# Dense and gathered token tiles in a two-stage expert layer: two and two with plain fp32 products, in place of three and one with split fp32r products

## What was changed

All four tiles of a stage are now two dense and two gathered ones. The first stage gathers tiles 0 and 1, the second tiles 2 and 1. The weights and activations are no longer split: the query, score, down and up products are single fp32 products of the raw values. The 32 down steps are taken two at a time, and so are their silu and gate multiplications. There are 8 batches of gates a stage instead of 12, held in one pair of PSUM banks. The gathered rows are 66 a stage instead of 33; of these POOL adds some to the residual, after ACT scaled them, and DVE adds the others in PSUM. The products with the residual's factor 0.5 are folded into the gates and shares. The weight pairs have 8 buffers with no staging and no store of remainders, the gathered rows 10 buffers instead of 5. The diff is cut to its core, and most removed lines are left out.

```diff
+TILES = [(0, 1, 2, 3), (2, 1, 0, 3)]
+ND = 2
+DT = ND * P
+SEARCH = (0, 2, 3, 1)
...
+DUOS = STEPS // 2
+NWP = 8
+NROW = 10
+NTMP = 4
...
+GATES_AT = [[5, 6, 7, 8, 10, 11, 12, 13], [5, 6, 7, 8, 10, 11, 12, 13]]
+DVE_GATES_FROM = 12
+
+
+BESIDE = [[0, 0, 0, 2, 3, 4, 4, 4], [0, 0, 1, 2, 3, 4, 4, 4]]
+DOWN_PICKS = [sum(b) for b in BESIDE]
+LAG = 2
+
+LEFT = 12
...
+def pool_adds(s, k):
+
+    return k < DOWN_PICKS[s] or k % 4 == 0 and k < 56
...
+        w = sb("w", [P, NWP, 2, D])
+        rows = sb("rows", [P, NROW, 2 * D])
+        xT = sb("xT", [P, KC, TOK])
+        qT = sb("qT", [P, HEADS, TOK])
+        uT = sb("uT", [P, 2, D])
...
+                if p >= NWP:
+                    sp.wait_ge(used, p - NWP + 1)
+                sp.dma_start(w[:, p % NWP, :, :], weights_d[p % STEPS].rearrange("p (j d) -> p j d", j=2)).then_inc(w_in[p % NWP], 16)
...
+            def row_add(n):
+
+                s, k = divmod(n, ALL_PICKS)
+                if not pool_adds(s, k):
+                    return
+                t = TILES[s][k // PICKS]
+                pool.wait_ge(scaled, rows_scaled(n))
+                if rows_scaled(n) > 1:
+                    pool.wait_ge(added_pool, rows_scaled(n) - 1)
+                pool.tensor_tensor(xres[:, t, :], xres[:, t, :], rows[:, n % NROW, D:2 * D], ALU.add).then_inc(added_pool, 1)
...
+                if pool_adds(s, k):
+                    act.wait_ge(weighted, n + 1)
+                    row = rows[:, n % NROW, D:2 * D]
+                    act.activation(row, row, ACT.Copy, scale=hval[:, 2, k:k + 1]).then_inc(scaled, 1)
...
+            def x_up(s, g):
+
+                if g == 0:
+                    act.wait_ge(best_c, searched(s, 2))
+                else:
+                    act.wait_ge(best_c, searched(s, 1))
+                act.copy(K[:, X_BANK[g], :], xs[:, TILES[s][g], :]).then_inc(xs_up, 1)
...
+                dve.scalar_tensor_tensor(out=products[:, n % 2, :], in0=rows[:, n % NROW, 0:D], scalar=1.0, in1=K[:, X_BANK[g], :],
+                                         op0=ALU.mult, op1=ALU.mult, accum_out=hval[:, 0, k:k + 1]).then_inc(projected, 1)
...
+            def step(s, k):
+
+                if k < ALL_PICKS:
+                    project(s, k)
+                if k >= LAG:
+                    add(s, k - LAG)
...
+            search(0, 0)
+            dve.wait_ge(const_c, 8)
+            merge_all(0, 0)
+            search(0, 2)
+            merge_all(0, 2)
...
+                    if n % NB == 0:
+                        blocks_hot(s, n // NB)
+                    hots(s, n)
+                    if n == 0:
+                        search(s, 3)
+                    elif n == 1:
+                        merge_all(s, 3, 0, 5)
+                    elif n == 2:
+                        merge_all(s, 3, 5)
+                    if s:
+                        if n == 3:
+                            branch_sum(1)
+                            statistics(1, "ffn", 1)
+                        elif n == 4:
+                            normalise(1, "ffn", 1)
                     if n:
+                        gates_mult(s, n - 1)
+                    for k in beside(s, n):
+                        step(s, k)
+                gates_mult(s, BATCHES - 1)
+                for i in range(DVE_GATES_FROM, DUOS):
                     gate(s, i)
+                search(s, 1)
+                merge_all(s, 1)
+                for k in range(DOWN_PICKS[s], ALL_PICKS + LAG - (LEFT + LAG if s == 0 else 0)):
+                    step(s, k)
+                    if s == 0:
+                        if k == PICKS + LAG - 1:
+                            take_gathered(0, 0)
+                            statistics(1, "pre", 0)
+                        elif k == PICKS + LAG:
+                            normalise(1, "pre", 0)
+                        elif k == PICKS + LAG + 3:
+                            branch_sum(0)
+                            statistics(1, "ffn", 0)
+                        elif k == PICKS + LAG + 4:
+                            normalise(1, "ffn", 0)
+                    elif k == PICKS + LAG - 1:
+                        take_gathered(1, 2)
...
+                left = ALL_PICKS - LEFT
+                take_dense(0, 2)
+                statistics(1, "pre", 2)
+                take_dense(0, 3)
+                statistics(1, "pre", 3)
+                normalise(1, "pre", 2)
+                normalise(1, "pre", 3)
+                for k in range(left, left + 4):
+                    step(0, k)
+                branch_sum(2)
+                statistics(1, "ffn", 2)
+                branch_sum(3)
+                statistics(1, "ffn", 3)
+                normalise(1, "ffn", 2)
+                normalise(1, "ffn", 3)
+                for k in range(left + 4, left + 8):
+                    step(0, k)
+                search(1, 0)
+                merge_all(1, 0)
+                for k in range(left + 8, ALL_PICKS + LAG):
+                    step(0, k)
+                take_gathered(0, 1)
+                search(1, 2)
...
-            def three(out, lhs, rhs, first, last):
...
-                for k, (a, b) in enumerate(((H, H), (H, L), (L, H))):
-                    ins = pe.matmul(out, lhs(a), rhs(b), start=first and k == 0, stop=last and k == 2)
...
+                duo_w = weights_at(s * STEPS + i)
+                if i >= 2:
+                    pe.wait_ge(silu_done, s * DUOS + i - 1)
+                for b in range(2):
+                    for c in range(KC):
+                        ins = pe.matmul(down_out(i)[:, b, :], duo_w[:, b, c * P:c * P + P], xT[:, c, DT:], start=c == 0, stop=c == KC - 1)
...
+                ins = pe.matmul(K[:, OUT_BANK[d], :], hid[:, u, d * P:d * P + P], duo_w[:, u % 2, :], start=u == 0, stop=u == STEPS - 1)
...
+                        if i == CHAIN1_AT[0]:
+                            branch_transposed(1)
+                        if i == CHAIN1_AT[1]:
+                            branch_rank(1)
+                        if i == CHAIN1_AT[2]:
+                            branch_out(1)
+                        if i == CHAIN1_AT[3]:
+                            x_transposed(1, 1)
+                        if i == CHAIN1_AT[4]:
+                            pe.wait_ge(x_copied, turned(1, 1))
+                            tile_queries(1, 5)
+                        if i == CHAIN1_AT[5]:
+                            pe.wait_ge(q_copied, 8)
+                            scores(1, 1, 0)
+                            scores(1, 1, 1)
                     down(s, i)
...
+                pe.wait_ge(x_copied, turned(1, 3))
+                tile_queries(0, 2)
+                queries(1, 1, 0, 3)
+                pe.wait_ge(q_copied, 5)
                 scores(1, 0, 0)
                 scores(1, 0, 1)
+                queries(1, 1, 1, 7)
+                pe.wait_ge(q_copied, 7)
+                for place in (2, 3):
+                    for h2 in range(2):
+                        scores(1, place, h2)
```

More of the change, by code:

```diff
@@ L16 @@
 P = 128
-H, L = 0, 1
 D = 512
@@ L40 @@
 PICKS = 1 + HK
[L42 to L46, removed]
-WARM = 16
[L48 to L82, removed]
+ALL_PICKS = 2 * PICKS
+DUOS = STEPS // 2
+NWP = 8
+NROW = 10
+NTMP = 4
+WARM = 16
+GATES_AT = [[5, 6, 7, 8, 10, 11, 12, 13], [5, 6, 7, 8, 10, 11, 12, 13]]
[4 more added lines that the diff above has]
+LEFT = 12
+SCORE_BANKS = [[(6, 7), (4, 5), (6, 7), (2, 3)], [(0, 1), (4, 5), (6, 2), (3, 7)]]
+X_BANK, SUM_BANK = (6, 4), (7, 5)
+OUT_BANK = (2, 3)
+CHAIN_BANK = (6, 4, 0, 1)
+RANK_BANK = (7, 5, 2, 3)
+MATRIX_BANK = 1
+MATRIX_AT = [3, 9, 15]
+MATRIX_COPY = [24, 29, 34]
+CHAIN0_AT = (23, 24, 25, 29)
+CHAIN1_AT = (3, 4, 5, 8, 9, 11)
+def pool_adds(s, k):
+    return k < DOWN_PICKS[s] or k % 4 == 0 and k < 56
 def build_program():
@@ L245, in build_program @@
+        TURNED = [(0, 0), (0, 1), (0, 2), (0, 3), (1, 0), (1, 2), (1, 3), (1, 1)]
+        BRANCH = [0, 2, 3, 1]
+        TAKEN = [(0, 0), (0, 2), (0, 3), (0, 1), (1, 2), (1, 0), (1, 3), (1, 1)]
         NORM = 3
         MERGE = 10
[L248 to L257, removed]
@@ L301, in batches_before, with turned, branched, taken @@
-        def batches_before(i):
-            return [(d, b) for d in range(ND) for b in range(NB) if GATES_AT[d * NB + b] == i]
+        def turned(s, t):
+            return TURNED.index((s, t)) + 1
+        def branched(t):
+            return BRANCH.index(t) + 1
+        def taken(s, t):
+            return TAKEN.index((s, t)) + 1
+        def place_of(s, t):
+            return TILES[s].index(t)
+        def half_no(s, place, h2):
+            return (s * 4 + SEARCH.index(place)) * 2 + h2
+        def searched(s, place, h2=1):
+            return (half_no(s, place, h2) + 1) * 2
@@ new lines, in merged, with cut, gated_first @@
+        def merged(s, place, k=MERGE):
+            return (s * 4 + SEARCH.index(place)) * MERGE + k
+        def cut(s, d):
+            return GATES_AT[s][d * NB] + 1
+        def gated_first(s, i):
```

(243 more changed lines are left out.)

818 lines of the change are left out of this document (227 added, 591 removed).

## The program it belongs to

```python
def _L0_ffn_ref(x, Wq, keys, e_down, e_up):
    q = (x @ Wq).reshape(b, t, H, 2, DK)
    sim1 = einsum('bthd,hkd->bthk', q[..., 0, :], keys[:, :, 0, :])   # sim2 with side 1
    s1, i1 = top_k(sim1, K)                                           # s2, i2 likewise
    all_scores = (s1[..., :, None] + s2[..., None, :]).reshape(b, t, H, K * K)
    all_indices = (i1[..., :, None] * NK + i2[..., None, :]).reshape(b, t, H, K * K)
    final_scores, pk_idx = top_k(all_scores, K)
    final_indices = take_along_axis(all_indices, pk_idx, axis=-1)
    w_down, w_up = e_down[final_indices], e_up[final_indices]
    hidden = silu(einsum('btd,bthkd->bthk', x, w_down)) * relu(final_scores)
    return einsum('bthk,bthkd->btd', hidden, w_up)

def _L0_attn_ref(u, A_factors, W_b_rank, W_b_state, W_c_rank, W_c_model, D_vec):
    state = _apply_butterfly(u @ W_b_rank @ W_b_state, A_factors)
    return state @ W_c_rank @ W_c_model + D_vec * u

x = x + 0.5 * _L0_ffn_ref(_layernorm(x), ...)
x = x + _L0_attn_ref(_layernorm(x), ...)
x = x + 0.5 * _L0_ffn_ref(_layernorm(x), ...)
```

## Baseline

| | |
|---|---|
| time, median of 3 runs | 445.6 us (444.81 to 454.86) |
| span of the profiled execution, slowest core | 447.3 us |
| PE busy | 389.0 us, 87% |
| weight loads of PE | 345.1 us, 77% |
| DVE busy | 355.3 us, 79% |
| POOL busy | 245.7 us, 55% |
| ACT busy | 228.4 us, 51% |
| moved by DMA | 62.59 MB |
| span of the eight cores | 437.5 to 447.3 us |

### Profiler output for the unedited kernel

One profiled execution on the slowest core, in us unless ns is written; L12 is line 12 of the kernel. 1 busy time (PEld: TensorE's weight loads), 2 busy tenths in 40 slices (PEclk: granted clock), 3 DMA queues, 4 the chain that ended last, 5 costly groups with the idle time before them and its releaser, 6 DMA issues.

```text
span 447.3 us, 8563 instructions; the slowest of 8 cores (437.5 to 447.3 us)
## 1 busy us (share of the span) xinstructions
PE 389.0 (87%) x2173; PEld 345.1 (77%) x2173; DVE 355.3 (79%) x840; ACT 228.4 (51%) x573; POOL 245.7 (55%) x244
## 2 busy tenths in 40 slices
PE   5798739879898979899869999799999996989887
PEld 5798639879888857667757889799999994767765
DVE  2699946998476989999874589848756598899995
ACT  2333327557646555656622313567776655565561
POOL 3827996486855679889521100001415155989872
PEclk9899959989998999999989999989999999999999
DMA  7407554576444435455360122715544432434542
GB/s 187 135 1 202 177 151 132 134 221 215 126 155 124 130 117 153 147 166 189 132 228 8 48 96 73 249 58 188 194 153 144 151 114 96 128 123 138 171 148 95
DMA packets 30065, 62.59 MB, mean 140 GB/s; under 512 B 9707, under 2 KB 10347, under 8 KB 30016
## 3 DMA queue, kind: packets, MB, share of 16 engines
q1 hardware_dynamic: 20512, 54.05, 37.8%
q0 software_dynamic: 9504, 7.98, 6.7%
HBM read 79.21 MB, written 9.44 MB: 198 GB/s over the span
## 4 chain that ended last, share of the span: by engine, by line
PE 39%; DVE 17%; issue 15%; DMA 12%; ACT 8%; POOL 7%; DVEq 0%; ACTq 0%; SPq 0%; POOLq 0%
PE B L988 22%; PE O L1036 8%; DMA rows<-experts,idx 6%; PE O L988 5%; DMA raw<-weights 4%; DVE w L866 4%; DVE rows L820 3%; DVE B L836 3%; ACT w L505 3%; POOL hs L392 3%; ACT hot L543 3%; DMA hid<-query_weights 2%; POOL w L385 2%; DVE gated L802 1%; PE O L1100 1%
## 5 line engine op out<-in xcount | busy, mean ns | idle before, releaser
L988 PE MATMUL O<-w,hs 128*128 128x512 f32 x576 | 138.8, 395 | 16.7 <-POOL hs L392 9.3
L988 PEld LDWEIGHTS O<-w,hs 128*128 128x128 f32 x576 | 105.6, 188 | 48.6 <-issue 27.4
L988 PE MATMUL B<-xT,w 128*128 128x384 f32 x768 | 141.2, 340 | 0.0
L988 PEld LDWEIGHTS B<-xT,w 128*128 128x128 f32 x768 | 133.9, 190 | 0.1
L406 POOL DMA_INDIRECT rows<-experts,idx x64 | 79.3, 1239 | 60.2 <-DVE share L766 37.2
L505 ACT CAST w<-raw 128x512 fp32r<-128x512 f32 x128 | 78.3, 616 | 26.2 <-DMA raw<-weights 17.9
L385 POOL TENSOR_TENSOR w<-raw,w 128x512 fp32r<-128x512 f32 x36 | 49.2, 1378 | 49.8 <-ACT w L505 49.4
L1036 PE MATMUL O<-hot 128*128 128x128 f32 x384 | 53.8, 300 | 22.9 <-ACT hot L543 19.1
L1036 PEld LDWEIGHTS O<-hot 128*128 128x128 f32 x384 | 51.0, 212 | 26.8 <-issue 26.8
L392 POOL TENSOR_TENSOR hs<-hid,hs 128x384 fp32r<-128x384 f32 x56 | 59.7, 1069 | 14.2 <-ACT hs L582 13.0
L866 DVE TENSOR_TENSOR w<-raw,w 128x512 fp32r<-128x512 f32 x60 | 60.6, 1011 | 2.5 <-ACT w L505 2.5
(11 more groups left out here) (99 smaller groups left out, 407.4 us busy)
## 6 DMA issues: line engine op xcount, KB each, us to landing
raw<-weights SPq DMA_DIRECT2D x64, 512.0 KB
lows<-w SPq DMA_DIRECT2D x16, 512.0 KB, 5.2
w<-lows SPq DMA_DIRECT2D x16, 512.0 KB, 5.3
xres<-x SPq DMA_DIRECT2D x4, 256.0 KB, 5.6
hid<-query_weights SPq DMA_DIRECT2D x2, 512.0 KB, 7.8
rows<-last_expert POOLq DMA_DIRECT2D x2, 512.0 KB
rows<-experts,idx POOLq DMA_INDIRECT x64
y<-xres SPq DMA_DIRECT2D x4, 256.0 KB, 2.1
```

Source lines behind the costliest of these rows:

```text
L988: ins = pe.matmul(out, lhs(a), rhs(b), start=first and k == 0, stop=last and k == 2)
```

## Timing with the edit

Slower: a run takes 7.2% more time than it did.

The changed kernel takes 478.8 us (median of 6 runs, 475.2 to 483.2). Beside the kernel before on the same chip its ratio is 1.072, with a 95% interval of 1.063 to 1.082: it is slower by 7%.

A forecast was written before the change was run, and what follows sets the result against it. TensorE was taken to bound the down phases, and TensorE with DVE's and GpSimd's remainders and gathered rows the up phases. From 445.6 us, 52 of TensorE's work and 12 of waits go: about 382 us, 8 in 10 between 362 and 408.

The forecast's parts named there:

- TensorE's work: On TensorE, dense products go from 267 to 221 us and gate batches save 14; work falls by some 52 us.
- GpSimd and the gathered rows: On GpSimd, 64 further gathers at 1.24 us and about 53 row sums: about 130 us a stage, close to TensorE's stage.
- DVE's last rows: Going through a stage, the second's picks on DVE end about 10 us after TensorE's last product, losing part of the gain.
- The sum over GpSimd: On GpSimd, about 53 further sums of gathered rows cost 1.2 to 1.4 us each by the nearest row.
- DVE: On DVE, remainders, one-hots and gates go, further gathered rows bring some 54 us; work falls by about 45 us.
- The waits for remainders: On TensorE, some 12 us of its waits for remainders go.
- The rival: Gathered chain of GpSimd, DVE and ACT keeps 2.49 us a row, ending at about 455 us; slower by over 2%: 0.04.

## Review

### Why the prediction was wrong

The prediction was 382 us (362 to 408) and faster; the kernel took 478.8 us, 7% slower than before.

**TensorE's work: right, at full clock.** It was said that a plain product costs 0.43 us at 256 columns and 0.87 at 512, and that TensorE's work falls by 52 us. At full clock eight down products took 3.46 us (0.43 each) and 64 up products 55.2 us (0.86 each):

```profile
362.70 55.17 PE L968 MATMUL K<-w,hid 128*128 128x512 f32 x128 [1.00 <-ACT tmp L527]
```

With zero dense weights, which kept the clock up in most stretches, TensorE was busy for 343.8 us on the slowest core against 389.0 before: 45 us less.

**The clock: left out of the sum.** In the changed kernel's second up phase, on its slowest core, the granted clock was 0.81 with TensorE busy for all of it, which is neither of the two levels 1.2 and 2.4 GHz; the 64 products took 67.5 us, and the kernel before had 1.00 in its second up phase. That put TensorE's busy time back to 383 us. At the end it costs about 14 us: with zero weights the kernel still took 465.1 us, and the two cores of the changed kernel that kept a mean clock of 0.89, with TensorE busy for 341 us, needed 461.7 and 465.7.

**GpSimd and the gathered rows: the step that failed, and the main cause.** The prediction gave GpSimd 130 us a stage, "close to TensorE's stage", and let DVE's last rows end about 10 us after TensorE's last product; its sum, 445.6 - 52 - 12, has no term for either. The size was not far off (255.3 us busy in two stages); the place was. GpSimd can't use the whole stage. It loads ten rows, then was busy for 5.7 us in the 46 us from 53 to 99, since no buffer came free: DVE's first product with a row, in its order among the gate batches, came at 83 us, and ACT's scaling of that row at 98. The other 56 rows then take 56 x 1.30 us of loads and 26 x 1.79 us of sums, 119 us by its own pitch, and ran from 99 to 235 us, while the up phase was over at 210. In the second stage the last load starts 18 us after TensorE's last product, and the kernel ends 30 us after it; on a core with full clock in that phase (461.7 us) 44 us after it. With 62 of the 132 rows of a core shrunk to 8 columns and without their loads, the kernel took 415 us by its median and 402 at best, 7 to 10% under the kernel before. With only those 62 loads left out it took 431 us (37 to 41 us less by cores of like clock). With only DVE's part of those rows shrunk it took 459. So the doubled gathered rows, and in them first the issue of the loads on GpSimd, made the kernel slower. The whole difference of 64 to 73 us holds a part of the clock. With zero weights and with shrunk rows all eight profiled cores had a clock of 1.00 in the second up phase, and the lowest times of these two are 462.7 and 402.0. So without the clock's part the added rows cost about 61 us, more than the 45 that TensorE saved: 445 - 45 + 61 is 461 us, and the clock adds the rest. The cost of these rows is measured. That their late start has a large part in it is read from the trace only: no run let the rows start earlier.

**The sum over GpSimd: priced by spans.** A row sum was put at 1.2 to 1.4 us from the nearest row, and it is reported with 1.27. It takes 1.79 by the pitch of the loads around it, as the next load starts 0.78 us behind its end.

**DVE: right in direction, and that it is not the limit.** Its work was to fall by about 45 us; its busy time fell by 60, to 295.2. With DVE's part of half of the rows gone and GpSimd's kept, GpSimd held four rows with one sum at 6.9 us, against 7.0.

**The waits for remainders: right that they go, but others came.** TensorE's waits for hidden remainders, of which 12 us were to go, were 16.7 us before and are gone. In the down phase of the second stage it now stands for 20 of 114 us, for gate multiplications, for one-hot copies and for the late tile's norm. Its idle time as a whole rose from 58 to 93 us, and to 130 on the slowest core with zero weights. What part of the waits in the down phases the single pair of gate banks makes was not tried.

**The rival.** The prediction named a gathered chain that keeps 2.49 us a row and ends at 455 us, and held slower for 4% likely. It had the right side and the right chain, and came near the measured 478.8 partly by luck. Its 2.49 us was the pitch of DVE in the kernel before, with 1.3 us of a weight remainder between each product and sum, and the change takes that remainder away. The pitch was then 1.75 us a row at the end of a stage, set by GpSimd, but the chain started late in it, which the rival had not either.

### What to carry to other kernels

When work moves from a busy engine to a chain through several others, ask when the chain can start, and not only how long it is: compare its remaining length at the moment when its buffers first turn over with what is left of the main engine's stage. For GpSimd take the start-to-start spacing of its instructions, which here was 30% over the reported span for a load, and 40% for a sum. An engine's busy share is no measure of room: GpSimd was 54% busy here, and its loads were still running when TensorE had finished in both stages.

### What the runs showed of the hardware

- With dense plain fp32 products of full fp32 values on eight cores some cores fell to a granted clock of 0.81 with TensorE never idle: 67.5 us for 64 products of 512 columns, against 55.2 us at 1.00. Other cores of the same execution stayed at 1.00 in the same phase. With zero weights the phase ran at 1.00, and so did plain products of rounded high parts (89.0 us busy of 89.0). The Trainium skill ("TensorE: Matmul & The Clock Gate", section "Seeing it yourself") states a peak-current limit that takes the whole die to 13/16 of 2.4 GHz once three of its cores run dense matmuls, and that depends on the data. The 0.81 agrees with 13/16, and the run with zero weights with the part on data. On the whole die it differs: from 380 to 410 us cores 0 and 1 had 0.81, and cores 2 and 3 of the same die 1.00.
- The same full fp32 weights ran at 1.00 in the second up phase of all eight cores when half of the gathered rows were shrunk, and at 0.81 on all eight when only the loads of these rows were left out. So neither dense products on all cores nor their data alone settle the clock here. Which other work beside them does, and whether the rounding of the operands is what kept the clock up in the kernel before, was not tried by itself.
- A plain fp32 product of 256 columns costs 0.43 us and one of 512 columns 0.86 at full clock, against 3 x 0.174 us (0.52) for three fp32r products of 384 columns and 3 x 0.232 (0.70) for three of 512.
- GpSimd's indirect loads start 1.30 us apart back to back in the changed kernel (1.26 to 1.27 in two of the other runs), and 3.09 us apart with a 128x512 sum between them.
